# Attention and experts as one program part, and a re-ordered last attention period

### What does this kernel compute?

```python
# x: 8 batches, 3 coordinates, 512 tokens, 192 values
xb = 2.0 * jnp.pi * xyz[..., None] * freq_bands            # embedding: sines and cosines
feat = jnp.concatenate([jnp.sin(xb), jnp.cos(xb)], axis=-1)
h = jnp.einsum('bnf,of->bno', feat.reshape(b, n, -1), W)
# attention: 12 heads of 16
attn = softmax(jnp.einsum('bhnd,bhmd->bhnm', q, k) * 16 ** -0.5)
h = layernorm(h + (attn @ v) @ w_proj.T + b_proj)
# experts: 8, top 2, capacity 1280, filled in token order (cumsum over all tokens)
top_p, top_i = top_k(softmax(h @ gate_w.T), 2)
z = 2.0 * buf; z = z * rsqrt(mean(z * z) + 1e-6) * norm_w
y = buf + (silu(z @ w1) * (z @ w3)) @ w2
out = layernorm(h + weighted_sum_of_two(y))
```

### What was edited?

First, both parts are written as five functions each, one per engine, and called one after the other in one block. Expert tensors now follow on waits for two semaphores: `attended`, raised by VectorE after its last tail, and `scattered` and `first_in` for the transfers.

Second, in the last period (batch 7) first-pass units 0 to 15 go through the two pairs; units 16 to 23, and all tail steps of batches 6 and 7, go through `tokacc` as a third buffer. The projection of batch 6 is cut into four pieces, after steps 2 to 5 of the first pass; units 19 to 23 stand among groups 0 to 2 of the second pass; the other tail steps stand at groups 6, 8 and 10. VectorE normalises the last third of batch 6's attention before the maxima and takes the squares that ScalarE took. The diff, cut (re-indented code left out):

```diff
-LATE_TAIL = [2, 4, 6, 8]
+LAST_UNITS = V2 + A24[0:16]
+LAST = BATCHES - 1
+PROJECT_AT = {2: 0, 3: 1, 4: 2, 5: 3}
+RESIDUAL_AT = 7
+LATE_A = {0: (None, 19), 1: (20, 21), 2: (22, 23)}
+LATE_ROWS_LAST = 3
+LATE_TAIL = {6: 1, 8: 2, 10: 3}
+
+def third_use(kind, u, j=None):
+    if kind == "a":
+        return 1 + u - 16
+    return 12 + u if j == LAST else (0, 9, 10, 11)[u]
...
+        attention = tok_attention(...)
+        rest = experts(...)
+        block = keep.enter_context(nc.Block())
+        @block.sync
+        def _(sp):
+            attention[0](sp)
+            rest[0](sp)
...
# VectorE, last period
+            def last_attention():
+                residual, spreads, normed, turned, scaled, picked, placed, lengths = tail(LAST - 1, LAST)
+                normalise(LAST - 1, QUADS - 1)
+                for g, two, _ in twos(LAST):
+                    for kind, u in two:
+                        if kind == "a":
+                            at = unit(LAST, ("a", u))
+                            maximum(u, filled_up(dve, LAST, at), left[place(LAST, at)[0]])
+                    if g == RESIDUAL_AT:
+                        residual()
+                for u in range(16, A_UNITS):
+                    maximum(u, third_filled(dve, third_use("a", u)), third_left)
+                spreads()
+                dve.wait_ge(mlate_full, LAST + 1)
+                nc.vector.tensor_copy(mrow[1][...], psM[...]).then_inc(mlate_in, 1)
+                normed()
+                lengths()
+                turned()
+                normalise(LAST, 0)
+                scaled()
+                picked()
+                normalise(LAST, 1)
+                placed()
+                normalise(LAST, QUADS - 1)
+                residual, spreads, normed, turned, scaled, picked, placed, _ = tail(LAST, LAST)
+                for part in (residual, spreads, normed, turned, scaled, picked, placed):
+                    part()
...
+            last_attention()
+            dve.sem_inc(attended, 1)
...
# TensorE
+            def third_free(k):
+                if k:
+                    pe.wait_ge(third_left, k)
+                else:
+                    pe.wait_ge(low_in, 3 * BATCHES)
+                return raw
...
+                    if is_last(i) and g in PROJECT_AT:
+                        projection(i - 1, i, [PROJECT_AT[g]])
...
+                if is_last(i):
+                    first_pass(i, 16)
+                    has_left(pe, i, unit(i, ("a", TILES * EARLY - 2)))
+                    has_left(pe, i, unit(i, ("a", TILES * EARLY - 1)))
+                    maxima_rows(0, mrow_full)
+                    first_pass(i, 17)
+                    first_pass(i, 18)
                 pe.wait_ge(mrow_spread[0], 32 * (i + 1))
...
-                    if n == LATE_ROWS_AT:
+                    if n == (LATE_ROWS_LAST if is_last(i) else LATE_ROWS_AT):
...
+                    early_a, late_a = LATE_A[n] if is_last(i) and n in LATE_A else (None, None)
+                    if early_a is not None:
+                        first_pass(i, early_a)
+                    if is_last(i) and n in LATE_TAIL:
+                        tail[LATE_TAIL[n]](i - 1, i)
                     if n:
                         weigh(n - 1)
+                    if late_a is not None:
+                        first_pass(i, late_a)
                 for n in range(NPV):
-                    if is_last(i) and n in LATE_TAIL:
-                        tail[LATE_TAIL.index(n)](i - 1, i)
                     group(n)
...
# experts, in place of the border between two blocks
+        sp.wait_ge(attended, 1)
+        sp.wait_ge(scattered, BATCHES * 16 * TILES * TOPK)
         pair(0, True, first=True)
...
+        pe.wait_ge(attended, 1)
         turn(0, 0)
...
+        act.wait_ge(attended, 1)
+        act.wait_ge(first_in, 16 * 3)
...
+        dve.wait_ge(first_in, 16 * 3)
```

More of the change, by code:

```diff
@@ L698, in _, with scalar @@
             attention(BATCHES - 2, BATCHES - 1, None)
[L699 to L706, removed]
+            last_attention()
+            dve.sem_inc(attended, 1)
+        def scalar(act):
             def turns(bt, e):
@@ L848, in _, with tensor @@
             squares(BATCHES - 1)
-        @block.tensor
-        def _(pe):
+        def tensor(pe):
             def embed(bt, slot):
@@ L1086, in _, with experts @@
             scatter(BATCHES - 1)
-def experts(nc, w13, w2, buf, ybuf, h1d, out, cst, firsts, h1_all, cw, gap_all, kept_all):
+        return sync, vector, scalar, tensor, gpsimd
+def experts(nc, w13, w2, buf, ybuf, h1d, out, cst, firsts, h1_all, cw, gap_all, kept_all, keep, first_in, scattered,
+            attended):
     NG, GS = 5, 2 * P
@@ new lines, in experts @@
+    sb = lambda name, shape, dt=F32: keep.enter_context(nc.sbuf_tensor(name, shape, dt))
+    ps = lambda name, shape: keep.enter_context(nc.psum_tensor(name, shape, F32))
+    sem = lambda name: keep.enter_context(nc.semaphore(name))
+    nws, w13_first, w2_first, later = firsts
+    nwp = sb("nwp", [P, 3, 1])
+    nwq = sb("nwq", [P, 3, 1])
+    w13r = [w13_first, sb("w13r1", [P, 3, 2 * HID])]
+    w2r = [w2_first, sb("w2r1", [P, CH, D])]
+    w13h = [sb(f"w13h{p}", [P, 3, 2 * HID], F32R) for p in range(2)]
@@ new lines, in experts @@
+    ysb = [sb(f"ysb{s}", [P, 2, D]) for s in range(2)]
+    rest = [sb(f"rest{s}", [P, D]) for s in range(2)]
+    second = sb("second", [P, NT])
+    total = sb("total", [P, NT])
+    keepw = sb("keepw", [P, NT])
+    psT = ps("psT", [P, 4, GS])
+    psG = [ps(f"psG{c}", [P, 2, GS]) for c in range(CH)]
+    psY = [ps(f"psY{s}", [P, 512]) for s in range(2)]
+    w_in = [sem(f"w_in{p}") for p in range(2)]
+    z_got = [sem(f"z_got{s}") for s in range(NG)]
+    h1_got, kept_h1 = sem("h1_got"), sem("kept_h1")
@@ new lines, in experts @@
+    f_early = later.rearrange("p (b t k d) -> p b t k d", t=TILES, k=TOPK, d=D)
+    r = h1_all[:, :, :].rearrange("p (b t) d -> p b t d", t=TILES)
+    sums = sb("sums", [P, BATCHES, TILES])
+    less = sb("less", [P, BATCHES, TILES])
+    squares = sb("squares", [P, BATCHES, TILES])
+    rstd = sb("rstd2", [P, BATCHES, TILES])
+    shift = sb("shift", [P, BATCHES, TILES])
+    got = [sem(f"got{b}") for b in range(BATCHES)]
+    sum_step, less_in, squares_in = sem("sum_step"), sem("less_in"), sem("squares_in")
@@ new lines, in vector, with scale_of, split, group @@
+    def vector(dve):
+        def scale_of(ep, p):
+            e = 2 * ep + p
+            if not (isinstance(ep, int) and ep == 0):
+                dve.wait_ge(wl_in, 3 * e - 3)
+            nc.vector.tensor_copy((nwp, nwq)[p][:, :, :], nws[:, :, bass.ds(e, 1)]).then_inc(nwp_in, 1)
+            dve.wait_ge(nwp_in, e + 1)
+        def split(ep, p, x):
+            if x == 0:
+                scale_of(ep, p)
+            raw, hi, lo, scale = pieces(p, (nwp, nwq)[p])[x]
+            if lo is None:
+                return
+            dve.wait_ge(wh_in, (2 * ep + p) * 4 + x + 1)
+            nc.vector.scalar_tensor_tensor(out=lo, in0=raw, scalar=scale, in1=hi.bitcast(F32), op0=ALU.mult,
+                                           op1=ALU.subtract).then_inc(wl_in, 1)
+        def group(ep, m):
+            dve.wait_ge(zh_in, ep * PG + m + 1)
+            for rows, k in ((slice(64, P), 1), (slice(0, P), 2)):
+                last = nc.vector.tensor_tensor(zz[m % 2][rows, k, :], psT[rows, k, :],
+                                               zz[m % 2][rows, k, :].bitcast(F32), ALU.subtract)
+            last.then_inc(zl_in, 1)
+        def low(ep, m, c):
+            dve.wait_ge(ah_in, (ep * PG + m) * CH + c + 1)
+            nc.vector.tensor_tensor(al[m % 2][:, c, :], av[:, c, :], ah[m % 2][:, c, :].bitcast(F32),
+                                    ALU.subtract).then_inc(al_in, 1)
+        def leave(ep, m):
+            for s in range(2):
+                dve.wait_ge(rest_in, 2 * (ep * PG + m) + s + 1)
+                if s == 0 and (m >= 2 or not (isinstance(ep, int) and ep == 0)):
+                    dve.wait_ge(y_out[m % 2], 32 * (ep * NG + m // 2))
+                nc.vector.tensor_tensor(ysb[m % 2][:, s, :], psY[s][:, 0:D], rest[s][:, :], ALU.add).then_inc(y_in, 1)
+        def pair(ep, more, first=False):
+            for m in range(PG):
+                nxt = following(ep, m, more)
+                if nxt:
+                    group(*nxt)
+                for c in range(CH):
+                    n = (ep * PG + m) * CH + c
+                    dve.wait_ge(sg_in, n + 1)
+                    if c == 0:
+                        dve.wait_ge(al_in, (ep * PG + m) * CH + 1)
+                    nc.vector.tensor_tensor(av[:, c, :], sg[:, c, :], psG[c][:, 1, :], ALU.mult).then_inc(av_in, 1)
+                    dve.wait_ge(av_in, n + 1)
+                    dve.sem_inc(g_free, 1)
+                    if c:
+                        low(ep, m, c - 1)
+                low(ep, m, CH - 1)
+                if m:
+                    leave(ep, m - 1)
+                elif not first:
```

(45 more changed lines are left out.)

733 lines of the change are left out of this document (322 added, 411 removed).

### Where does the old version spend its time?

One profiled execution on the slowest core, in us unless ns is written; L12 is line 12 of the kernel. 1 busy time (PEld: TensorE's weight loads), 2 busy tenths in 40 slices (PEclk: granted clock), 3 DMA queues, 4 the chain that ended last, 5 costly groups with the idle time before them and its releaser, 6 DMA issues. The chain is left out here.

```text
span 1481.6 us, 23655 instructions
## 1 busy us (share of the span) xinstructions
PE 1318.0 (89%) x8352; PEld 1084.7 (73%) x8352; DVE 921.2 (62%) x1606; ACT 812.9 (55%) x1270; POOL 210.4 (14%) x244
## 2 busy tenths in 40 slices
PE   7989999999999999999999999987728998999970
PEld 7978848857875885787588578733327998999970
DVE  7337636845873783587378358557526675676646
ACT  6535555476456546645654664362406665666637
POOL 0000000110020011002001100200221353223323
PEclk9999989999999999999999999996658999999985
DMA  8731011012011101201110120022006323332126
GB/s 337 289 54 25 23 30 50 12 52 51 30 43 34 44 19 43 51 29 43 34 44 19 43 51 17 23 49 71 32 32 246 108 94 114 114 102 62 48 65 223
DMA packets 66802, 105.53 MB, mean 71 GB/s; under 512 B 24689, under 2 KB 45279, under 8 KB 65202
## 3 DMA queue, kind: packets, MB, share of 16 engines
q1 hardware_dynamic: 58770, 91.06, 19.8%
q0 software_dynamic: 6912, 12.63, 2.5%
q10 hardware_dynamic: 1056, 1.00, 0.3%
HBM read 52.46 MB, written 34.68 MB: 59 GB/s over the span
## 5 line engine op out<-in xcount | busy, mean ns | idle before, releaser
L864 PE MATMUL tokacc<-wk,early 128*128 128x192 f32 x3456 | 598.0, 331 | 11.9 <-ACT early L726 10.4
L864 PEld LDWEIGHTS tokacc<-wk,early 128*128 128x128 f32 x3456 | 561.3, 191 | 48.6 <-issue 34.5
L620 DVE TENSOR_REDUCE mx<-pair 128x2 f32<-128x1024 f32 x192 | 225.6, 1218 | 73.7 <-PE pair L952 70.4
L799 ACT ACTIVATE pr<-pair 128x1024 f32<-128x1024 f32 x192 | 184.9, 1041 | 88.2 <-PE pair L993 88.1
L715 ACT ACTIVATE early<-early,fb 128x1024 int32<-128x1024 f32 x96 | 109.8, 1144 | 163.4 <-PE tokacc L864 157.8
L441 DVE SCALAR_TENSOR_TENSOR early<-early,fb 128x1024 f32<-128x1024 f32 x96 | 122.8, 1279 | 115.3 <-ACT early L715 114.5
L1233 PE MATMUL psG<-zz,w13h 128*128 128x256 f32 x960 | 170.7, 286 | 0.0
L726 ACT ACTIVATE early<-early 128x1024 f32<-128x1024 f32 x112 | 113.6, 1014 | 60.8 <-DVE early L458 60.7
L1233 PEld LDWEIGHTS psG<-zz,w13h 128*128 128x128 f32 x960 | 138.1, 192 | 0.0
L1233 PE MATMUL psG<-zz,w13l 128*128 128x256 f32 x640 | 128.8, 283 | 0.0
L1476 POOL DMA_INDIRECT pick_out<-ysb,zin x80 | 87.5, 1094 | 228.7 <-DVE ysb L1397 215.4
(11 more groups left out here) (141 smaller groups left out, 1509.6 us busy)
## 6 DMA issues: line engine op xcount, KB each, us to landing
early<-in_x SPq DMA_DIRECT2D x16, 512.0 KB, 3.7
slot_rows<-pr SPq DMA_DIRECT2D x4, 1930.0 KB, 16.4
zin<-slot_rows SPq DMA_DIRECT2D x40, 193.0 KB, 2.4
pick_out<-osb SPq DMA_DIRECT2D x8, 768.0 KB, 19.1
early<-in_w SPq DMA_DIRECT2D x4, 1536.0 KB, 6.6
w13r<-in_w SPq DMA_DIRECT2D x4, 1536.0 KB, 6.7
wk<-in_wtok SPq DMA_DIRECT2D x9, 576.0 KB, 9.6
qx<-high SPq DMA_DIRECT2D x160, 32.0 KB, 1.9
```

The costliest lines, as they stand in the source:

```text
L620: nc.vector.tensor_reduce(mx[x][:, t, k:k + n + 1:n], p[:, :, :], AX.X, ALU.max, negate=True).then_inc(left[place(i, unit(i, ("a", u)))[0] ...
L799: nc.scalar.activation(pr[:, n % 2, 2 * j:2 * j + 2, :], p[:, :, :], ACT.Exp, scale=HD ** -0.5).then_inc(left[place(i, u)[0]], 1)
L864: last = nc.tensor.matmul(tokacc[:, t, 0:D], feat[:, slot % RING_F, m * SEQ + t * P:m * SEQ + (t + 1) * P], wk[:, kt, :], start=(slot == 0 ...
```

### How long did it take before?

| what | value |
|---|---|
| time, median of 3 | 1484.08 us |
| profiled execution: its own time, its span | 1483.51 us, 1481.6 us |
| mean granted TensorE clock (1 is full) | 0.935 |
| TensorE matmuls, VectorE, ScalarE, GpSimd busy | 1318.0, 921.2, 812.9, 210.4 us |
| last period: first product of the first pass | 991.49 us |
| VectorE from the first maximum of it, 8 maxima | 992.10 us, 9.14 us |
| first product of its second pass | 1019.37 us |
| last weighting of its second pass, start | 1063.47 us |
| last index of the last tail, start on VectorE | 1094.79 us |
| first expert transposes on TensorE, start | 1116.38 us |

### What was expected?

In the last period VectorE was taken to bound the first pass, ScalarE or TensorE the second. Border 4.6 plus last normalisation 7.5 made 12.1 us, taking 1484.1 to 1472 us, range 1465 to 1479.

### What happened to the run time?

Change in run time: -0.6%.

The changed kernel took 1474.16 us (median of 5 runs, 1472.22 to 1474.47), the kernel before 1481.26 us (5 runs, 1480.16 to 1484.42, the three of the section before among them): a ratio of 0.994, 95% interval 0.9912 to 0.9968. In a later comparison the changed kernel took 1472.89 us and the kernel before 1482.11, ratio 0.9925 (0.9902 to 0.9948). A ratio here is the one on record with its interval and not the quotient of the two medians beside it, so the two can differ, by up to two thousandths; where they do, the interval decides.

The account below looks back on a forecast made before the run.

Parts of the forecast that it names:

- The border, 4.6 us: Between attention and experts: the first expert rows can be requested once the last scatter has landed, about 4.6 us less.
- All of it counts: At the border: TensorE's first expert work hangs on the load of expert rows, so the whole 4.6 us is saved.
- The last normalisation 7.5 us sooner: Last period, end of second pass: last normalisation expected near 1058 instead of 1065.33; batch 7's serial tail behind it unchanged.
- The projection in pieces, "6 us less": Last period: batch 6's projection leaves the second pass and fills TensorE's waits for maxima in the first, 6 us less.
- hardly starts earlier: Last period's second pass: maxima 0 to 15 end some 5 us sooner, but normalisation (2 us) and spreading maxima (4 us) precede it.
- The counting step at group 10: Last period's second pass: counting may wait 3 us for picks that stand behind a 5 us normalisation.
- The clock, 0 to 6 us: Last period's second pass: a denser TensorE stays at the upper clock for more of the six last groups, 0 to 6 us less.
- The way to the slower side: Clock low all period, groups 3 us, late products 0.8 us each, border gap kept for code: 1486 us; slower given 0.03.

### Why was the prediction right, and where its sum was not?

The forecast was 1472 us in a range of 1465 to 1479, by 4.6 us at the border and 7.5 us in the last period. It came to 1474.16 us against 1481.26. That is 7.1 us less by the medians and 8.9 by the ratio, where 12.1 had been forecast; the time itself came so near because the kernel before, too, was 2.8 us under the 1484.08 that the sum began from. The later comparison gave 9.2 us (1472.89 against 1482.11).

The measured outcome has two causes. The larger is the new order of the last period: alone, with two blocks kept, it gave 1477.18 us against 1484.48 (ratio 0.9962, 0.9934 to 0.999), and the last normalisation came 69.2 us after the period's first product instead of 76.7. The other is the border: from the last scatter's end to the first request of expert rows 7.06 us before, 1.48 after; with one block alone the kernel took 1480.0 us against 1484.48 (ratio 0.9991, 0.9966 to 1.0015, so by its time alone it could be nothing). Within the new order no single move was shown to carry the gain; most of it showed as less time at TensorE's lower clock.

**The border, 4.6 us.** Right in mechanism, and nearly right in size because two errors cancelled. Last index to request fell from 18.21 to 13.45 us, 4.8. The prediction let the request wait until the rows had landed, 2.4 us after the last scatter's end; it went out 1.48 us after it, so the gap shrank by 5.58 us and not 4.6. But one scatter issue took 1.78 us instead of 0.97, because experts' work now runs beside it. The gap is bound to the two blocks: with one block and the old last period it was 1.56 us, with two blocks and the new one 7.10. What filled it is GpSimd's drain at the end of the block, 5.30 us from 1107.5 to 1112.8. "All of it counts" did not hold to the end: the first transposes came 2.89 instead of 3.38 us after the request, but from the first expert product to the end the kernel took 362.3 us instead of 360.6. That is not tied to the border: with two blocks and the last first pass filled with extra products it was 362.5, with two blocks and the new order 360.6. The span's lead shrinks by it from 12.0 to 10.3 us.

**The last normalisation 7.5 us sooner.** 7.06 us sooner in the trace, 7.55 by the count from the period's first product. That the total was met is in good part luck. The trace of the kernel before is one execution, with the lower clock through the end of its second pass; in another execution of the same old order, with the upper clock there, the last normalisation came at 72.2 us after the period's first product instead of 76.7, and in the repeat of the changed kernel at 70.7 instead of 69.2. And of the terms behind the total, the largest was worth nothing and one that brought something was missing.

**The projection in pieces, "6 us less".** This is the term that failed. The prediction let the pieces fill time in which TensorE waits for VectorE, and charged nothing for them there. Put back whole into the second pass, the projection left the last normalisation where it was (70.8 us after the period's first product against 70.7 in the repeat of the changed kernel): it lengthened the second pass by 3.7 us and let it start 3.6 us sooner. With the clock at its lower level in the first pass a piece takes 2.29 us (1.24 at the upper), twice the 1.14 us that a maximum takes on VectorE, so the two pairs that TensorE fills ahead run dry; and the residual stands among the maxima. The median was 1.6 us higher with the projection put back (1474.44 against 1472.89), within what the intervals leave open.

**The second pass "hardly starts earlier".** It started 1.1 us later, for those reasons; with the projection out of the first pass it started 2.4 us earlier than in the kernel before.

**A term that was missing: the wait for the transposes of batch 6's rows.** Before, these stood two groups of work behind the projection, and TensorE waited 1.89 us for the chain residual, statistics, root, scaling, and then 0.88 us for the emptied bank; the step between the two weightings took 5.76 us. After, the chain runs behind the maxima, the transposes stand at group 6, TensorE does not wait for the rows, and the step with the transposes takes 3.17 us: 2.6 us less. Moving the transposes one group later in the kernel before, alone, took 1.4 us out of the trace by the fifth weighting, with a ratio of 0.9983 (0.996 to 1.0006). In the changed kernel, with the projection put back into the second pass and the transposes only one group behind it, closer than they ever stood, TensorE idled 4.36 us and the last normalisation came 3.0 us later than with the projection alone put back; the ratios are 0.9966 (0.9943 to 0.9989) and 0.9948 (0.9917 to 0.9978). So the wait is real and hangs on the distance, but the old order's share of it is 1.4 to 2.8 us and not the 3.0 or 4.36 of that closer order. The late first pass is a term of the same size: undone, it cost 1.2 to 2.8 us by the traces.

**The counting step at group 10.** Feared at 3 us, it waited 0.78 us.

**The clock, 0 to 6 us, "a denser TensorE should stay at the upper level".** In the trace the clock came out as said, 0.83 from 1042 to 1052 us instead of 0.61. But the reason does not hold. In the kernel before TensorE was busy without a gap there and slow, and after it was the less dense of the two, 9.57 us of 10.00. With TensorE kept busier by extra products in the first pass of the old order, the clock fell to 0.50 and stayed there while TensorE was busy 12.00 us of 12.00. And the same old order had, in another execution, the upper clock through the end of the second pass, 4.5 us less to the last normalisation. The clock's part is no accident of one execution, though: over all executions the mean granted clock was 0.938 in the median before and 0.942 after, and with the new order alone 0.941 against 0.937 on the same chip. An estimate at equal mean clock, about 1.2 us for each 0.001, leaves 0.1 us of the new order's gain, 3.4 of the border's and 2.8 of the whole. So most of what the order brought showed as less time at the lower level. Which of its moves does that, and why the clock dips where it does in the second pass, was not settled by any run.

**The way to the slower side** (clock low throughout, the gap kept for code) did not occur; no trace with one block had a gap over 1.7 us.

### What carries over to other kernels?

A piece of work moved into another engine's shadow is free only while it fits there at the lower clock; compare its length at both levels with the unit that the shadow is made of. When a step depends on a chain over three engines, count the groups of work between the chain's start and the step that uses it: one group apart showed as 4.4 us of idle TensorE, two as 1.9 us and three as none, and the place is a single number. At a border between two blocks look at the drains too, which no table of busy time shows: GpSimd's took 5.3 us here. Where the clock alone moves single executions by more than the change is worth, lay the stages of two traces over each other, counted from a common point, and take the sum from stages, not from spans; and do not build a sum on the slow end of one execution, which the next one may not have.

### What did the runs show of the hardware?

The granted clock fell from 2.4 to 1.2 GHz in a stretch in which TensorE was fully busy, and stayed there under full load. In the kernel before TensorE was busy 2.00 us of 2.00 at the upper level, then the clock fell, and it was busy 16.00 of 16.00 at the lower (stretch, length, busy us by engine, clock, DMA share, GB/s):

```profile
1042.00:1044.00 2.00, 2.00 (x22) 1.57 (x15) 0.00 (x0) 1.12 (x2) 0.00 (x0) 1.00 0.00 0
1045.00:1061.00 16.00, 16.00 (x66) 4.57 (x66) 10.96 (x36) 10.29 (x11) 5.56 (x6) 0.50 0.09 30
```

In the kernel with extra products four of them took 1.21 us from 1005.55 us on and 2.07 from 1007.87 on, and the stretch from 1008 to 1020 us had 12.00 us busy at 0.50. The Trainium skill, "TensorE: Matmul & The Clock Gate", Part 1, ties the lower level to idle stretches and the upper to sustained busy ones. The fall in the maxima's stretch of the kernel before agrees with that loosely: TensorE was busy 1.89 us of the 4.00 from 994 to 998, where the clock fell, though no single gap there was over 0.7 us. The full load at the lower level does not agree, and the measurement decides.

A GpSimd instruction that issues an indirect DMA took 1.78 us instead of 0.97 in the trace of after, when VectorE split the experts' weights beside it:

```profile
1090.27 2.48 DVE L1517 SCALAR_TENSOR_TENSOR w13l<-early,nwp,w13h 128x1024 fp32r<-128x1024 f32 x2 [1.30 <-ACT w13h L1427]
1090.61 1.78 POOL L1208 DMA_INDIRECT slot_rows<-z,sidx  x1 [0.31 <-issue]
1092.70 0.97 POOL L1208 DMA_INDIRECT slot_rows<-z,sidx  x1 [0.30 <-issue]
```

The last index to the last scatter's end is 11.1 us with two blocks and 11.9 to 12.0 with one, in every trace. The Trainium skill, "GPSIMD Engine Reference", section Specifications, says that GpSimd's way into SBUF contends with VectorE instructions that have two SBUF inputs; this one has two, and the 0.8 us agree with it. The earlier periods of the kernel before have such pairs too, and show when they cost something. Four scatters there took 1.79 or 1.80 us and one 1.52. Each of the five had begun inside such an instruction and ended 0.95 us after that instruction's end, about the length of a scatter alone. Scatters that began just before such an instruction took 0.97 us, though 0.9 us of them lay beside it:

```profile
424.65 1.28 DVE L441 SCALAR_TENSOR_TENSOR early<-early,fb 128x1024 f32<-128x1024 f32 x1
425.09 1.79 POOL L1070 DMA_INDIRECT slot_rows<-z,sidx  x1 [0.30 <-issue]
```

No run moved the pair apart.
